# The last turn of a gated delta layer in an order of its own, and ternary weights prepared one turn earlier

### Which function is being tuned?

```python
M = where(stril, einsum(k_beta, k) * decay, 0.0)
T = solve_triangular(eye + M, eye, lower=True)      # per batch, head and chunk
...                                                 # out from q, k, decay, T and v
h = core * rsqrt(mean(core * core, -1) + EPS)
h = norm_w * h * silu(z)
x = x + einsum('bsf,df->bsd', h, W_out)
# ternary layer
scale = 1.0 / clip(mean(abs(w)), 1e-5)
wq = clip(round(w * scale), -1, 1) / scale
```

### What was edited?

Stage b's loop now ends with turn six on TensorE, ScalarE and VectorE, and turn seven has an order of its own on each. In it `diagonal_y` of pair seven comes first, without `turn_h` of pair six ahead of it; its level transposes go into the two `PJ` banks instead of `ZT`. `gate`, the two `turn_h` and the two halves (by batch) of `y_out` of pair six stand between the steps of pair seven's levels. `heads` of pair six is split around the first `update`. The first transpose waits until VectorE has read the totals out of `PJ` (`scaled`), and `attend` waits for `ht_cp` of pair six. After the turn, `y_last` runs pair seven's output product in two halves by head, each with its own wait for `hT`.

The work on the ternary weights moves: `sums` from the middle of turn six to the end of turn five on ScalarE; `total` in turn six from behind `y_out` to behind `gate`; on VectorE both scales and the first `quantise` behind turn six's first updates, the second behind its `add_y`. SyncE's and GpSimd's orders stay as they were (their loop is spelled `range(-2, PAIRS)`).

```diff
...
     KK = [PZ, PY]
-    TURNS = range(-2, PAIRS)
+    TURNS = range(-2, PAIRS - 1)
+    LAST_TURN = PAIRS - 1
...
-    def turned(x):
-        return ZT[x][:, 0:2 * P].rearrange("p (v b k) -> p v b k", v=2, b=2)
+    def level_bank(i, x):
+        return PJ[x] if i == LAST_TURN else ZT[x]
+    def turned(i, x):
+        return level_bank(i, x)[:, 0:2 * P].rearrange("p (v b k) -> p v b k", v=2, b=2)
...
             rows_out()
-            for i in TURNS:
+            for i in range(-2, PAIRS):
...
-            for i in TURNS:
+            for i in range(-2, PAIRS):
...
-            def y_out(i):
-                pe.wait_ge(ht_cp, 2 * i + 2)
-                if has(i + 2):
-                    pe.wait_ge(at_done, 2 * i + 6)
-                if i:
-                    pe.wait_ge(x_acc, i)
-                for x in range(2):
-                    pe.wait_ge(wo_in[x], 16 * i + 16)
-                for b in range(B):
+            def y_out(i, batches=range(B)):
+                if 0 in batches:
+                    pe.wait_ge(ht_cp, 2 * i + 2)
+                    if has(i + 2):
+                        pe.wait_ge(at_done, 2 * i + 6)
+                    if i:
+                        pe.wait_ge(x_acc, i)
+                    for x in range(2):
+                        pe.wait_ge(wo_in[x], 16 * i + 16)
+                for b in batches:
...
                                              start=(x + r == 0), stop=(x + r == 2))
+                if B - 1 in batches:
+                    last.then_inc(yp_mm, 1)
+            def y_last():
+                pe.wait_ge(x_acc, LAST_TURN)
+                for x in range(2):
+                    pe.wait_ge(ht_cp, 2 * LAST_TURN + x + 1)
+                    pe.wait_ge(wo_in[x], 16 * LAST_TURN + 16)
+                    for b in range(B):
+                        for r in range(RATIO):
+                            last = pe.matmul(PY[:, b * D:(b + 1) * D], hT[x][:, b * RATIO + r, :], wo[x][:, r, :],
+                                             start=(x + b + r == 0), stop=(x + r == 2), skip_group_check=True)
...
                 if k == 0:
-                    if i:
+                    if i == LAST_TURN:
+                        pe.wait_ge(env["w_c"]["scaled"], 2)
+                    elif i:
...
                 for v in range(2):
-                    last = pe.transpose(ZT[x][:, v * P:(v + 1) * P], T[i % 2][:, x, 2 * v:2 * v + 2, :].rearrange("p u k -> p (u k)"), ident)
+                    last = pe.transpose(level_bank(i, x)[:, v * P:(v + 1) * P], T[i % 2][:, x, 2 * v:2 * v + 2, :].rearrange("p u k -> p (u k)"), ident)
...
                 pe.wait_ge(at_done, 2 * i + x + 1)
+                if i == LAST_TURN:
+                    pe.wait_ge(ht_cp, 2 * i)
...
                     gate(i, 0)
+                if i == PAIRS - 2:
+                    pe.wait_ge(sq_done, 2 * PAIRS)
+                    for k in range(2):
+                        env["w_c"]["total"](k, PJ[k])
...
                     y_out(i - 1)
-                if i == PAIRS - 2:
-                    pe.wait_ge(sq_done, 2 * PAIRS)
-                    for k in range(2):
-                        env["w_c"]["total"](k, PJ[k])
...
                     attend(i, 1)
-            env["busy"](PJ[0], 12)
-            turn_h(PAIRS - 1, 0)
-            turn_h(PAIRS - 1, 1)
-            y_out(PAIRS - 1)
+            i = LAST_TURN
+            diagonal_y(i, 0, 0)
+            diagonal_y(i, 0, 1)
+            level_turn(i, 0, 0)
+            level_turn(i, 0, 1)
+            gate(i, 0)
+            diagonal_z(i, 0, 0)
+            diagonal_z(i, 0, 1)
+            turn_h(i - 1, 0)
+            for x in range(2):
+                diagonal_y(i, 1, x)
+                level_turn(i, 1, x)
+            turn_h(i - 1, 1)
+            gate(i, 1)
+            diagonal_z(i, 1, 0)
+            diagonal_z(i, 1, 1)
+            y_out(i - 1, range(0, 1))
+            for x in range(2):
+                level_turn(i, 2, x)
+                last_y(i, x)
+            y_out(i - 1, range(1, 2))
+            last_z(i, 0)
+            last_z(i, 1)
+            apply(i, 0)
+            apply(i, 1)
+            attend(i, 0)
+            attend(i, 1)
+            env["busy"](PZ, 12)
+            turn_h(i, 0)
+            turn_h(i, 1)
+            y_last()
...
                 act.wait_ge(tr_mm, 2 * LEV * i + 2 * k + x + 1)
-                act.copy(Tt[x][:], turned(x)).then_inc(tt_cp, 1)
+                act.copy(Tt[x][:], turned(i, x)).then_inc(tt_cp, 1)
...
                     for side in range(2):
-                        last = act.copy(TT[0][SIDE[b], side:U:2, SIDE[b]], turned(0)[SIDE[side], :, b, :])
+                        last = act.copy(TT[0][SIDE[b], side:U:2, SIDE[b]], turned(i, 0)[SIDE[side], :, b, :])
...
                     newest(j, 1)
-                if i == PAIRS - 2:
-                    env["w_c"]["sums"](0, DT[:, 0:4, :].rearrange("p g n -> p (g n)"))
...
                     silu(j, 0)
-                if i == PAIRS - 2:
-                    env["w_c"]["sums"](1, DT[:, 4:8, :].rearrange("p g n -> p (g n)"))
...
                         decays(k)
+                if i == PAIRS - 3:
+                    for k in range(2):
+                        env["w_c"]["sums"](k, DT[:, 4 * k:4 * k + 4, :].rearrange("p g n -> p (g n)"))
+            i = LAST_TURN
             for x in range(2):
-                outputs(PAIRS - 1, x)
+                outputs(i - 1, x)
+            level_y(i, 0, 0)
+            level_y(i, 0, 1)
+            level_turn(i, 0, 0)
+            level_turn(i, 0, 1)
+            gates(i, 0)
+            turn_h(i - 1, 0)
             for x in range(2):
-                turn_h(PAIRS - 1, x)
+                level_y(i, 1, x)
+                level_turn(i, 1, x)
+            turn_h(i - 1, 1)
+            gates(i, 1)
+            last_turn(i)
+            level_y(i, 2, 0)
+            level_y(i, 2, 1)
+            for x in range(2):
+                outputs(i, x)
+            for x in range(2):
+                turn_h(i, x)
...
                     for side in range(2):
-                        last = dve.tensor_copy(TT[1][SIDE[b], side:U:2, SIDE[b]], turned(1)[SIDE[side], :, b, :])
+                        last = dve.tensor_copy(TT[1][SIDE[b], side:U:2, SIDE[b]], turned(i, 1)[SIDE[side], :, b, :])
...
                     conv(j, 0, range(TAPS - 1))
-                if i == PAIRS - 1:
-                    env["w_c"]["quantise"](1, PJ[1])
...
                     update(i, 0, 1)
+                if i == PAIRS - 2:
+                    for k in range(2):
+                        env["w_c"]["scale"](k, PJ[k])
+                    env["w_c"]["quantise"](0)
...
                     add_y(i - 1)
+                if i == PAIRS - 2:
+                    env["w_c"]["quantise"](1)
...
                     keys(j)
-                if i == PAIRS - 2:
-                    env["w_c"]["quantise"](0, PJ[0])
+            i = LAST_TURN
             for x in range(2):
-                variance(PAIRS - 1, x)
+                variance(i - 1, x)
+            heads(i - 1, 0)
+            update(i, 0, 0)
+            update(i, 0, 1)
+            heads(i - 1, 1)
+            update(i, 1, 0)
+            update(i, 1, 1)
+            last_turn(i)
+            add_y(i - 1)
+            corner(i, 0)
+            corner(i, 1)
+            weight(i, 0)
+            weight(i, 1)
             for x in range(2):
-                heads(PAIRS - 1, x)
-            add_y(PAIRS - 1)
+                variance(i, x)
+            for x in range(2):
+                heads(i, x)
+            add_y(i)
...
              wsum=sb("c_wsum", [P, 2]), wmean=sb("c_wmean", [P, 2]), wscale=sb("c_wscale", [P, 2]),
-             wsum_done=sem("c_wsum_done"), tot_mm=sem("c_tot_mm"), wq_done=sem("c_wq_done"))
+             wsum_done=sem("c_wsum_done"), tot_mm=sem("c_tot_mm"), scaled=sem("c_scaled"), wq_done=sem("c_wq_done"))
...
-    def quantise(k, bank):
+    def scale(k, bank):
+        nc.vector.wait_ge(w["tot_mm"], k + 1)
+        nc.vector.tensor_scalar(wmean[:, k:k + 1], bank[:, 0:1], 1.0 / (C_IN * D), 1e-5, ALU.mult, ALU.max).then_inc(w["scaled"], 1)
+        nc.vector.wait_ge(w["scaled"], k + 1)
+        link(nc.vector.reciprocal(wscale[:, k:k + 1], wmean[:, k:k + 1]))
+    def quantise(k):
         src = w["w"][k][:]
-        nc.vector.wait_ge(w["tot_mm"], k + 1)
-        link(nc.vector.tensor_scalar(wmean[:, k:k + 1], bank[:, 0:1], 1.0 / (C_IN * D), 1e-5, ALU.mult, ALU.max))
-        link(nc.vector.reciprocal(wscale[:, k:k + 1], wmean[:, k:k + 1]))
...
-    w.update(load=load, sums=sums, total=total, quantise=quantise)
+    w.update(load=load, sums=sums, total=total, scale=scale, quantise=quantise)
...
```

### What did one profiled run look like?

The page is one execution under the profiler, slowest core; times in us unless marked ns, Lnnn a source line. Parts: engine busy times, 40 slices in busy tenths (PEclk is TensorE's granted clock), DMA queues, the critical chain, the costliest instruction groups (busy, mean ns, idle before and its releaser), DMA issues. The chain is left out here.

```text
span 831.8 us, 14813 instructions
## 1 busy us (share of the span) xinstructions
PE 728.2 (88%) x5523; PEld 564.2 (68%) x5524; DVE 489.2 (59%) x1171; ACT 402.6 (48%) x1097; POOL 162.6 (20%) x351
## 2 busy tenths in 40 slices
PE   5975657999999989795779999999999988987998
PEld 4864545888888877675546666776667776765655
DVE  1726665768878873633446666666666523884561
ACT  1605798567558555233645555555556422331320
POOL 1011454157547544000000000000000010000000
PEclk9767868999999999697699999999999999999999
DMA  5004312733133112007174121111100016000000
GB/s 207 1 1 168 119 32 65 255 112 109 29 97 112 24 47 63 2 26 156 46 255 79 19 36 19 25 30 19 36 19 14 8 41 270 1 1 0 1 0 13
DMA packets 44279, 53.23 MB, mean 64 GB/s; under 512 B 28880, under 2 KB 34256, under 8 KB 42960
## 3 DMA queue, kind: packets, MB, share of 16 engines
q1 hardware_dynamic: 42928, 50.16, 19.7%
q0 software_dynamic: 1280, 2.12, 2.4%
HBM read 50.90 MB, written 1.36 MB: 63 GB/s over the span
## 5 line engine op out<-in xcount | busy, mean ns | idle before, releaser
L1095 DVE SCALAR_TENSOR_TENSOR b_yc<-b_cpad,b_slab,b_yc 128x256 f32<-128x256 f32 x192 | 90.4, 542 | 18.7 <-ACT b_yc L949 18.5
L1714 ACT COPY d_Pt<-bank 128x512 f32<-128x512 f32 x96 | 51.6, 589 | 99.1 <-PE bank L1644 99.0
L1784 DVE TENSOR_REDUCE d_nm<-scores 128x1 f32<-128x1024 f32 x64 | 75.3, 1219 | 9.4 <-PE scores L1637 9.4
L1725 ACT ACTIVATE d_Pr<-scores,d_negm 128x1024 f32<-128x1024 f32 x64 | 70.7, 1109 | 17.7 <-DVE d_negm L1787 17.7
L1644 PEld LDWEIGHTS bank<-cst,d_Pr 128*128 128x128 f32 x512 | 56.1, 141 | 31.0 <-issue 24.7
L1644 PE MATMUL bank<-cst,d_Pr 128*128 128x128 f32 x512 | 69.2, 278 | 1.9 <-ACT d_Pr L1725 1.1
L700 PE MATMUL bank<-xnT,b_slab 128*128 128x256 f32 x256 | 63.7, 401 | 5.9 <-ACT b_cpad L940 5.9
L1637 PE MATMUL scores<-d_KM,d_Q 64*128 64x512 f32 x256 | 63.6, 615 | 3.9 <-ACT d_Q L1709 3.8
L1657 PE MATMUL bank<-d_Pt,d_KV 128*64 128x128 f32 x1024 | 63.0, 276 | 0.0
L1657 PEld LDWEIGHTS bank<-d_Pt,d_KV 128*64 128x64 f32 x1024 | 55.2, 137 | 10.4 <-issue 10.4
L700 PEld LDWEIGHTS bank<-xnT,b_slab 128*128 128x128 f32 x256 | 50.6, 203 | 14.1 <-issue 7.2
(11 more groups left out here) (339 smaller groups left out, 1515.3 us busy)
## 6 DMA issues: line engine op xcount, KB each, us to landing
b_slab<-in_b_slab SPq DMA_DIRECT2D x16, 520.0 KB, 3.5
b_wz<-in_b_wz SPq DMA_DIRECT2D x16, 256.0 KB, 3.3
b_wo<-in_b_wo SPq DMA_DIRECT2D x16, 256.0 KB, 2.9
d_w<-in_d_w SPq DMA_DIRECT2D x16, 224.0 KB, 2.7
b_DT<-b_cs SPq DMA_DIRECT2D x2, 1536.0 KB, 9.9
f_w<-in_f_w SPq DMA_DIRECT2D x3, 896.0 KB, 9.1
c_w<-in_c_w SPq DMA_DIRECT2D x2, 1024.0 KB, 6.1
d_wo<-in_d_wo SPq DMA_DIRECT2D x1, 2048.0 KB, 11.2
```

Of the source, the lines that this page charges most:

```text
L1095: dve.scalar_tensor_tensor(yc[x][:, ch], src, tap, yc[x][:, ch], ALU.mult, ALU.add).then_inc(conv_step, 1)
L1714: act.copy(Pt[g][:].rearrange("p j q -> p (j q)"), TP[g % 2]).then_inc(pt_cp[g % 2], 1)
L1725: act.activation(Pr[b][:, keys], scores[:, 2 * k:2 * k + 2, :].rearrange("p g k -> p (g k)"), ACT.Exp, bias=negm[:, b:b + 1], accum_out=su ...
L1784: last = dve.tensor_reduce(nm2[:, b, k:k + 1], scores[:, 2 * k:2 * k + 2, :].rearrange("p g k -> p (g k)"), AX, ALU.max, negate=True)
```

### How fast was the old version?

| | |
|---|---|
| median of 3 runs | 836.91 us (836.86 to 842.02) |
| profiled execution | 833.58 us, of which the span from first to last instruction 831.8 us |
| stage b in the profile | about 56 to 380 us of the span |
| turn six, turn seven, pair seven alone | about 310 to 338, 338 to 370, 370 to 380 us |

### Faster or slower?

New time over old: 0.9893, so faster.

The changed kernel takes 829.94 us (median of 10 runs, 823.41 to 834.86) where the kernel before takes 837.73 us (10 runs, 836.86 to 842.02). By the medians that is 7.8 us, 0.9%. The ratio over all these runs is 0.9893, 1.1%, with a 95% interval of 0.9861 to 0.9924, which is 6.4 to 11.6 us; the means, 838.5 and 829.5 us, differ by 9.0. The profiled execution took 830.2 us with a span of 828.4.

The account below looks back on a forecast made before the run. It took TensorE's 7.5 us between pairs six and seven as bound by queue order and bank ZT, not data. Outputs 7.3 us earlier plus 0.8 from y_last made 8.1: 836.9 - 8.1 = 828.8 us, range 825.3 to 832.3.

Parts of the forecast that it names:

- Weight sums: Two 1.9 us sums cost nothing in ScalarE's idle 4.92 us ending turn five; up to 0.6 us returned evens with totals.
- Rounding in turn six: On VectorE behind the first updates: second updates start 0.35 us late; alone, attend of pair six ends at 338.4.
- What the rounding does to GpSimd: Pair seven's solve gets one step per VectorE instruction in turn six, ending 5.9 us late at 333.0.
- not slowed: Rival on GpSimd's solve: no effect from roundings, pair seven starts at 338.4, total 825.7 us; chance 0.15.
- stopped throughout: Rival on GpSimd's solve: no step during the six roundings, pair seven starts at 343.1, total 830.4 us; chance 0.13.
- The return trip: Between solve and turn seven: solve ends at 333.0, transfers complete T at 341.4, pair seven's diagonal_y starts at 341.5.
- The new order: Turn seven on TensorE: 15.6 us from pair seven's first product to last_z, at clock 1.00, so last_z at 357.1.
- The tail: Turn seven, last_z to first square of outputs: 4.3 + 0.1 us instead of 5.9, with 1.5 more as the bound.
- y_last: Pair seven's output product after turn seven: halves start at 374.7 and end at 378.4 instead of 379.2, gaining 0.8 us.
- From the sum to the time: The 8.1 us gain taken from the median of the runs, 836.9, giving 828.8; from the profiled execution, 825.5.
- Falls once while waiting: Rival: TensorE's clock falls once during its wait for T before turn seven, costing 3.3 us, total 832.1; chance 0.17.
- The lasting fall: Rival: low clock lasts from pair seven's start to its squares, 20.0 us becoming up to 40, 849 us at most; chance 0.05.

Follow-up runs that it names:

- e1: The changed kernel with both roundings moved from turn six to places in turn seven where VectorE waits: 824.12 us median, ratio 0.9828 to the kernel before.
- e7: The changed kernel with both roundings moved into turn seven, plus three small filler products on TensorE in turn six: 822.15 us median, ratio 0.9832.
- e5: The changed kernel with pair seven's output product whole again instead of in halves: 55.24 us from turn six's first diagonal_y to the last sum into X.
- e6: The changed kernel with three small filler products on TensorE in turn six: 55.76 us from turn six's first diagonal_y to the last sum into X.
- e3: The changed kernel with the roundings where the kernel before had them: 59.24 us from turn six's first diagonal_y to the last sum into X.

### Why the prediction came out, step by step

It forecast 828.8 us within 825.3 to 832.3, by a gain of 8.1 us; the runs give 829.94 and 7.8. The stretch that the sum was about gained 10.1 to 10.4, so the agreement in the total is better than the sum was, and that part of it is luck. The mechanism itself, a solve slowed step by step whose transfers hold turn seven, was as forecast.

- *Weight sums.* As predicted. They run at 299.37 to 303.3, and 1.00 us of the 4.92 of cover is left. In turn six `y_out` ends and `diagonal_y` begins without them: the second updates come at 11.55 in e1, 0.69 earlier than before. I had counted that gain as even with the totals' new place; the totals hide behind the gate, so 0.7 us was missed.
- *Rounding in turn six.* The second updates were to come 0.35 us late, and 0.6 more for the steps let through between (13.2); they came at 12.40, 0.16 late, and `attend` ended at 23.39 for 24.1. The 0.7 us missed above are most of that.
- *What the rounding does to GpSimd.* The rate from the earlier trace rows, one step per VectorE instruction, was right: solve at 17.98 for 18.1 (`add_y` let one step through, not two). This step carried the forecast. The two rivals beside it, not slowed and stopped throughout, both fall by the same rows: the steps are not 0.3 us long, and each rounding lets one in.
- *The return trip: mis-sized.* From the end of the solve to pair seven's first product I took 8.5 us, from a row in which SyncE's eight transfers were issued over 4.54 us. They took 3.65 us here, and the whole trip 7.04. So pair seven started at 25.02 for 26.6, and TensorE waited 1.63 us for 2.5. This is the greatest error in the sum, 1.5 us, of which 0.9 are the issues: one row was taken for the price, with no lower end. The eight were issued over 4.47 to 4.67 us in the three profiles of before and 4.86 in e7, over 3.64 or 3.65 in all nine others; why, stays open.
- *The new order.* 15.47 us for 15.6, all at clock 1.00. The pieces of turn six, added up at full clock, held.
- *The tail.* 4.34 us for 4.4.
- *`y_last`.* 1.04 us for 0.8; e5 gives 1.07 for this part alone.
- *From the sum to the time.* I subtracted the gain from the median, not from the profiled execution, because that execution lay 3.3 us under the median. The repeated profiles bear this out: its 452.6 behind the stretch is the lowest of the before profiles. The 2 us by which the sum fell short and the unsettled 1.8 behind the stretch (or chance) are of about one size with opposite signs. By the means the gain is 9.0 us, between the two.
- *The clock.* "Falls once while waiting" did not happen after a wait of 1.6 us, and did after 4.2 (e6) and, inside turn seven, after 3.8 (e3). The lasting fall, the one on the slow side, was seen in no kernel with the new order. What the working had not seen is that the old order loses its time to the clock at changing places: the 5.6, 1.8, 1.6 and 1.0 us hold for the first pair of profiles, the sum for every pair. Nor did it say how much of the sum would be clock: it counted the products of the new order and of the tail at 1.00 and so had this in its terms, but half of its 8.1 us was an earlier start, put down to the queue's order and the bank; measured, some six of the ten us are products that run faster.

### What carries over to other kernels?

A wait of one engine is a good place for work only if the work doesn't slow an engine that is on the critical path just then: the roundings were free for VectorE and cost GpSimd 5.8 us, and two other waits of the same engine took them for nothing. Compare two kernels by the stretch that the edit touches, counted from a mark of the kernel's own and over several profiles; the rest of the span scattered here by 5.5 and 9 us, nearly as much as the effect. When an order leaves the engine that sets the pace idle for some 4 us (3.58 before, 3.76 in e3, 4.23 in e6), reckon with the clock as well as with the gap, and look at whether a small filler ahead of a tail pays for itself: the stretch of e7 says so, its time of the whole doesn't yet.

### What did the runs show of the hardware that was not expected?

- Long roundings out of SBUF on VectorE and small steps on GpSimd take turns one to one: a step of 0.25 us becomes 1.18 to 1.38 beside a rounding of 1.23 to 1.29, and VectorE loses nothing (a rounding every 1.26 to 1.33 us, as when GpSimd is idle: 1.26 and 1.31 in e1).
- TensorE can be busy throughout and still run at the low clock: turn six's tail, 6.8 us busy in 6.8, at 0.50 behind narrow products and a wait of 1.45 us for the updates. With three products of ones (0.94 us) ahead of it, the tail from `last_z` to the end of `attend` took 5.4 us (e6, e7) for 7.9 to 8.3 (after three times, e1); the second and third profile of the kernel before have 5.4 without them.
- The low clock behind the changed stretch falls at different places and adds up to 31 to 48 us in executions of the same code. The Trainium skill ("TensorE: Matmul & The Clock Gate", section "Part 1: The HAM clock gate") says that what sets it doesn't start with the kernel but runs freely; that fits these profiles, and no run here tests it.
